# A recurrence over 64 positions, done position by position with the rotation folded into per-position weights

### What is the reference?

```python
h = layernorm(h + memory(h))
u = h @ Wi.T + bi                              # 128 real and 128 imaginary states
nu, theta, gamma = exp(params_log)
x[s] = u[s] + exp(-nu + 1j*theta) * x[s - 1]   # along the 64 positions of an image
y = concat(real(x), imag(x)) * gamma
h = layernorm(h + y @ Wo.T + bo)
```

### What does the change do?

The tile of the recurrent stage becomes one position of all 128 images. A first pass normalizes all eight blocks and stores the transposed features, twice (in both halves of the partitions), ordered by position. For each position the input and output weights are turned by that position's angle: ScalarE writes the cosine's part, GpSimd multiplies the sine's part for a group of eight positions at once and adds it, and TensorE transposes the input half. With these weights TensorE projects features straight to v, VectorE makes one step of the decay for the 128 images (256 elements a partition), and TensorE projects straight to features; the residual is a third matmul into the same sum. Groups of eight positions take the place of the blocks behind it. The rows of the result now stand position by position, so each output store writes pieces of 256 bytes.

```diff
-        wiT = sb("wiT", [P, 2, 2 * N], F32R)
-        decay = sb("decay_c", [N, IMG, SEQ])
+        KG = TILES
+        GROUPS = SEQ // KG
+        T_RING = 4 * KG
+        T = sb("T", [N, T_RING, 2, 2, D])
+        T_sin = sb("T_sin", [N, KG, 4 * D])
+        win = sb("win", [P, SEQ, N])
+        h2T = sb("h2T", [P, SEQ, 2, IMAGES // 2])
+        v_in = [sb(f"v_in{i}", [N, KG // 2, 2, IMAGES]) for i in range(2)]
+        ys = [sb(f"ys{i}", [N, KG, 2, IMAGES]) for i in range(2)]
...
             @block.gpsimd
...
+                for g in range(GROUPS):
+                    if g > 0:
+                        pool.wait_ge(q["table_ready"], g)
+                    pool.tensor_tensor(T_sin[:], spread(turned[:].rearrange("n o p d -> n (o p d)"), 1, KG),
+                                       spread(sin[:, g * KG:(g + 1) * KG], 2, 4 * D), ALU.mult
+                                       ).then_inc(q["table_sin"], 1)
+                    pool.wait_ge(q["table_sin"], g + 1)
+                    pool.wait_ge(q["table_cos"], (g + 1) * KG)
+                    lo = g * KG % T_RING
+                    t = T[:, lo:lo + KG].rearrange("n k o p d -> n k (o p d)")
+                    pool.tensor_tensor(t, t, T_sin[:], ALU.add).then_inc(q["table_ready"], 1)
...
             @block.tensor
...
+                def input_weights(g):
+                    pe.wait_ge(q["table_ready"], g + 1)
...
+                    for kk in range(KG):
+                        k = g * KG + kk
+                        last = nc.tensor.transpose(ps_w[:, kk * P:(kk + 1) * P],
+                                                   T[:, k % T_RING, 0].rearrange("n p d -> n (p d)"), ident[:])
...
+                def project_in(g, h):
...
+                            last = nc.tensor.matmul(ps_v[part][:, kk * IMAGES:(kk + 1) * IMAGES], win[rows, k, :],
+                                                    h2T[rows, k].rearrange("p r t -> p (r t)"),
+                                                    start=True, stop=True)
...
+                def project_out(g, h):
...
+                        nc.tensor.matmul(ps_y[g % 2][:, kk, :], h2T[:, k].rearrange("p r t -> p (r t)"),
+                                         half_id[:], start=True, stop=False)
+                        pe.wait_ge(q["ys_ready"], k + 1)
+                        for part in range(2):
+                            last = nc.tensor.matmul(ps_y[g % 2][:, kk, :], ys[g % 2][:, kk, part, :],
+                                                    T[:, k % T_RING, 1, part, :], start=False, stop=part == 1)
...
             @block.scalar
...
+                def table_cos(g, lo=0, hi=KG):
+                    if g >= 4 and lo == 0:
+                        act.wait_ge(q["y3_ps"], g - 3)
+                        act.wait_ge(q["table_ps"], 2 * (g - 3))
+                    for kk in range(lo, hi):
+                        k = g * KG + kk
+                        nc.scalar.activation(T[:, k % T_RING].rearrange("n o p d -> n (o p d)"),
+                                             ab[:].rearrange("n o p d -> n (o p d)"), ACT.Copy,
+                                             scale=cos[:, k:k + 1]).then_inc(q["table_cos"], 1)
...
+                def inputs(g, h):
+                    act.wait_ge(q["v_in_ps"], 2 * g + h + 1)
+                    if g > 0:
+                        act.wait_ge(q["ys_ready"], (g - 1) * KG + (h + 1) * (KG // 2))
...
+                            nc.scalar.activation(v_in[h][:, kk, part, :], ps_v[part][:, kk * IMAGES:(kk + 1) * IMAGES],
+                                                 ACT.Identity, bias=vb[:, part, k:k + 1]).then_inc(q["v_in_ready"], 1)
...
             @block.vector
...
+                def divide2(s, b):
+                    dve.wait_ge(q["root2"], b + 1)
+                    if b > 0:
+                        dve.wait_ge(q["h2T_ps"], b)
+                    norm2[b % 2].divide(nc, s, h2[:]).then_inc(q["h2_ready"], 1)
...
+                def step(k):
+                    g, kk = divmod(k, KG)
+                    dve.wait_ge(q["v_in_ready"], 2 * (k + 1))
...
+                    v.scalar_tensor_tensor(ys[g % 2][:, kk], before, rate[:, 0:1],
+                                           v_in[kk // (KG // 2)][:, kk % (KG // 2)],
+                                           ALU.mult, ALU.add).then_inc(q["ys_ready"], 1)
...
+                for g in range(GROUPS + 2):
+                    if g < GROUPS:
+                        for kk in range(KG):
+                            step(g * KG + kk)
+                    if 1 <= g <= GROUPS:
+                        center3(s, g - 1)
+                    if g >= 2:
+                        low(g - 2)
+                    if 1 <= g <= GROUPS:
+                        divide3(s, g - 1)
...
                 def store(b):
                     pool.wait_ge(q["result_ready"], b + 1)
-                    pool.dma_start(out[:, bass.ds(b * TILES, TILES), :], res[:]).then_inc(q["result_out"], 16)
+                    for r in range(2):
+                        pool.dma_start(by_position[r, :, b * TILES:(b + 1) * TILES, :], res[r * D:(r + 1) * D]
+                                       ).then_inc(q["result_out"], 16)
```

More of the change, by code:

```diff
@@ L1208, in recurrent @@
         z3 = sb("z3", [P, TILES, D])
-        h3 = sb("h3", [P, TILES, D])
-        norm2 = Norm(sb, "norm2")
+        norm2 = [Norm(sb, f"norm2{i}") for i in range(2)]
         norm3 = Norm(sb, "norm3")
[L1212 to L1218, removed]
+        ps_T = core.ps("ps_T2", [P, BLK], scope)
@@ new lines, in recurrent @@
+        ps_w = core.ps("ps_w", [P, BLK], scope)
+        ps_v = [core.ps(f"ps_v{i}", [N, HALF], scope) for i in range(2)]
+        ps_y = [core.ps(f"ps_y{i}", [P, TILES, D], scope) for i in range(2)]
+        names = """rec_in rec_cleared rec_params rec_rate rec_trig rec_prep rec_angle rec_step wi_ps rec_bcos table_sin
+            squares2 root2 h2_ready h2T_ps h2T_ready table_cos table_ready table_ps win_ready
+            v_in_ps v_in_ready ys_ready y3_ps z3_ready squares3 root3 h3_ready h3T_ps h3_high h3_stored"""
@@ L1219, in recurrent, with rows_of @@
         q = {n: core.sem(n) for n in names.split()}
+        PREP_AB, PREP_BIAS = 5, 9
+        def rows_of(b):
+            return H[:, b * TILES:(b + 1) * TILES, :]
         with nc.Block() as block:
@@ L1223, in _ @@
             def _(sp):
-                for i in range(2):
-                    sp.dma_start(wi_in[i * D:(i + 1) * D, :], ins["wiT"]).then_inc(q["rec_in"], 16)
-                for dst, name in ((bi, "bi"), (woT, "woT"), (plog, "plog")):
+                for dst, name in ((wi_in, "wiT"), (bi, "bi"), (woT, "woT"), (plog, "plog")):
                     sp.dma_start(dst[:], ins[name]).then_inc(q["rec_in"], 16)
@@ L1246, in _ @@
[L1246 to L1284, removed]
@@ L1288, in recurrent @@
-        FRONT, BACK = Norm.STEPS + 1, Norm.STEPS + 9
-        LOOPED = NBLK - 1
-        with nc.Block() as block:
+                pool.memset(y_start[:], 0.0).then_inc(q["rec_cleared"], 1)
+                pool.wait_ge(q["rec_prep"], PREP_AB)
+                pool.wait_ge(q["rec_trig"], 2)
+                for g in range(GROUPS):
[9 more added lines that the diff above has]
+                    pool.tensor_tensor(t, t, T_sin[:], ALU.add).then_inc(q["table_ready"], 1)
@@ L1294, in features_in @@
                     pe.wait_ge(q["h2_ready"], b + 1)
+                    if b >= 2:
+                        pe.wait_ge(q["h2T_ready"], b - 1)
+                    hold(pe, core.passed)
+                    ps = (ps_T, ps_w)[b % 2]
+                    for t in range(TILES):
+                        for i in range(2):
+                            last = nc.tensor.matmul(ps[i * D:(i + 1) * D, t * P:(t + 1) * P],
+                                                    h2[:, t, :], ident[:], start=True, stop=True)
@@ new lines, in features_in @@
+                    last.then_inc(q["h2T_ps"], 1)
+                def input_weights(g):
+                    pe.wait_ge(q["table_ready"], g + 1)
+                    if g > 0:
+                        pe.wait_ge(q["win_ready"], 2 * g)
+                    else:
+                        pe.wait_ge(q["h2T_ready"], NBLK)
+                    hold(pe, core.passed)
+                    for kk in range(KG):
+                        k = g * KG + kk
+                        last = nc.tensor.transpose(ps_w[:, kk * P:(kk + 1) * P],
+                                                   T[:, k % T_RING, 0].rearrange("n p d -> n (p d)"), ident[:])
+                        if kk in (KG // 2 - 1, KG - 1):
+                            last.then_inc(q["table_ps"], 1)
@@ new lines, in project_in @@
+                def project_in(g, h):
+                    n = 2 * g + h
+                    pe.wait_ge(q["win_ready"], n + 1)
+                    if n > 0:
+                        pe.wait_ge(q["v_in_ready"], KG * n)
+                    for kk in range(KG // 2):
```

(275 more changed lines are left out.)

86 lines of the change are left out of this document (23 added, 63 removed).

### What does the profiler show before the change?

One profiled execution on the slowest core, in us unless ns is written; L12 is line 12 of the kernel. 1 busy time (PEld: TensorE's weight loads), 2 busy tenths in 40 slices (PEclk: granted clock), 3 DMA queues, 4 the chain that ended last, 5 costly groups with the idle time before them and its releaser, 6 DMA issues. The chain is left out here.

```text
span 4954.7 us, 59814 instructions
## 1 busy us (share of the span) xinstructions
PE 4454.1 (90%) x19845; PEld 2178.1 (44%) x19845; DVE 4413.3 (89%) x12275; ACT 4054.5 (82%) x2624; POOL 356.1 (7%) x345
## 2 busy tenths in 40 slices
PE   4559999999999999999999999999999999533698
PEld 2324444444444444444444444444444444233354
DVE  6679999999999999999999999999999998577577
ACT  2249999999999999999999999999999999411011
POOL 0000000000000000000000000000000000112011
PEclk9999999999999999999999999999999999755799
DMA  5256667666766676667666766676667666100465
GB/s 129 75 126 160 156 158 176 154 158 159 172 162 159 155 176 160 159 161 177 158 156 160 175 164 156 157 178 159 157 160 173 157 159 160 33 0 0 150 246 182
DMA packets 229768, 739.54 MB, mean 149 GB/s; under 512 B 25249, under 2 KB 59378, under 8 KB 220114
## 3 DMA queue, kind: packets, MB, share of 16 engines
q1 hardware_dynamic: 205010, 649.20, 49.9%
q0 software_dynamic: 24192, 86.00, 10.5%
q10 hardware_dynamic: 256, 0.52, 0.1%
HBM read 698.92 MB, written 70.26 MB: 155 GB/s over the span
## 5 line engine op out<-in xcount | busy, mean ns | idle before, releaser
L903 PE MATMUL acc<-weight,table 128*128 128x512 f32 x7680 | 3392.6, 596 | 22.4 <-ACT weight L988 22.4
L1032 DVE TENSOR_TENSOR weight<-tile_a,tile_b 128x2048 f32<-128x2048 f32 x960 | 2212.8, 2305 | 132.9 <-DMA tile_a<-sT_all 61.0
L903 PEld LDWEIGHTS acc<-weight,table 128*128 128x128 f32 x7680 | 1436.2, 190 | 1701.1 <-issue 1643.7
L981 ACT ACTIVATE weight<-weight 128x2048 f32<-128x2048 f32 x960 | 1823.4, 1899 | 57.6 <-DVE weight L1032 55.2
L988 ACT ACTIVATE weight<-weight 128x2048 f32<-128x2048 f32 x960 | 1821.3, 1897 | 0.0
L903 PE MATMUL acc<-moved,table 128*128 128x512 f32 x512 | 230.3, 593 | 0.2 <-ACT moved L988 0.2
L1767 DVE SCALAR_TENSOR_TENSOR gated<-ps_h,nb,gateB 128x1024 f32<-128x1024 f32 x128 | 158.5, 1279 | 76.3 <-PE ps_h L1619 66.0
L1045 DVE MATCH_REPLACE8 rest<-listed,sims 128x64 f32<-128x64 f32 x1024 | 207.9, 216 | 0.0
L1049 DVE MATCH_REPLACE8 rest<-listed,rest 128x64 f32<-128x64 f32 x1024 | 202.5, 209 | 0.0
L142 ACT ACTIVATE norm_std<-norm_sumsq,eps 128x8 f32<-128x8 f32 x40 | 11.4, 299 | 233.5 <-DVE norm_sumsq L139 220.3
L1297 PE MATMUL ps_T<-ident,h 128*64 128x128 f32 x64 | 15.1, 418 | 188.6 <-DVE h L147 188.6
(11 more groups left out here) (221 smaller groups left out, 3722.1 us busy)
## 6 DMA issues: line engine op xcount, KB each, us to landing
tile_a<-sT_all SPq DMA_DIRECT2D x512, 512.0 KB, 8.3
tile_b<-sT_all SPq DMA_DIRECT2D x256, 512.0 KB, 8.5
moved<-sT_all SPq DMA_DIRECT2D x128, 512.0 KB, 7.5
moved<-sT_all POOLq DMA_DIRECT2D x128, 512.0 KB, 9.0
gateB<-gates_dram SPq DMA_DIRECT2D x64, 1024.0 KB, 5.7
sT_all<-sT SPq DMA_DIRECT2D x64, 512.0 KB, 5.7
rdenB<-rows_all SPq DMA_DIRECT2D x64, 512.0 KB, 13.1
table_sorted<-in_table SPq DMA_DIRECT2D x16, 1024.0 KB, 11.2
```

What stands on the lines that cost most here:

```text
L903: last = mm(acc[u % 2][:, cc], table[:, jp, i, low, :], buffer(u, d)[:, low, cc], start=c == 0, stop=c == CHUNKS - 1)
L981: a.activation(buffer(u, d)[:], buffer(u, d)[:], ACT.Prelu, alpha=STEEP).then_inc(q["bent"], 1)
L1032: v_.tensor_tensor(weight[n % RING][:], spread(tile_a[i % A_RING][:], 1, 2), tile_b[:, 2 * jp:2 * jp + 2], ALU.add).then_inc(q["sum_dve"], 1)
```

### How long did it take before?

| | |
|---|---|
| median time (lowest to highest) | 4961.36 us (4957.34 to 4961.75) |
| profiled execution: its time, its span | 4956.47 us, 4954.7 us |
| first vector operation of the recurrent stage, end of its last | 4290.4 us, 4618.5 us |
| from 4350 to 4400 us, busy of 50: PE, DVE, ACT, GpSimd | 14.02, 40.95, 5.12, 11.69 us |
| granted TensorE clock in that stretch | 0.50 |
| last output store issued | 4951.25 us |

### What happened to the run time?

New time over old: 0.9766, so faster.

| | before | after |
|---|---|---|
| median time | 4959.35 us | 4841.63 us |
| lowest to highest, four runs each | 4952.86 to 4961.75 us | 4837.33 to 4849.37 us |
| recurrent stage, first vector operation to end of the last | 328.1 us | 209.9 us |
| from there to the end of the span | 336.2 us | 340.3 us |

The ratio is 0.9766, with a 95% interval of 0.9749 to 0.9783: 2.3% faster, by 117.7 us. The profiled execution took 4842.08 us, with a span of 4840.0 us. The difference lies in the stage that was changed: 328.1 - 209.9 = 118.2 us; the stretch behind it got 4.1 us longer. The stage runs from 4289.87 to 4499.72 us of the span.

A forecast was written before the change was run, and what follows sets the result against it. VectorE's own order of work was taken to bound the recurrent stage: 40 + 88 + 20 + 47 = 195 us instead of 328, a gain of 133 us, less some 2 us for stores, giving 4830 us; range 4795 to 4880 us.

The forecast's parts named there:

- taking rotations and scans off it: Recurrent stage: removing the rotations and scans from VectorE, whose order of work sets the pace, shortens 328 us to 195 us.
- Taking the scans off VectorE: Recurrent stage: scans leave VectorE along with the rotations, together gaining 133 us; no separate size was given for the scans.
- 47 us of GpSimd's 75 us on VectorE's path: Recurrent stage: sixteen GpSimd multiplications of about 4.7 us make 75 us, of which 47 us delay VectorE.
- Which of VectorE's operations are held: Beside GpSimd's work: steps, centring, squaring and dividing are held; reductions and reads from PSUM are not.
- A group of eight positions: Regular part of the new stage: 11 us a group on VectorE, 88 us for eight groups.
- Eight steps: Within a group: each step of 256 elements takes 0.43 us plus about 0.03 us wait, eight of them 3.7 us.
- The wait for ScalarE's root: Within each group: VectorE waits 1.6 us for ScalarE's root.
- Bias, normalization and low half: Within each group: these VectorE operations take 5.7 us.
- The first pass: Start of the stage: eight normalizations, six operations of about 0.69 us each, plus transpose waits, 5 us a block, 40 us.
- filling and draining of the pipeline: Ends of the new stage: filling the pipeline and draining two groups, an estimate of 20 us.
- The output stores in 256-byte pieces: End of the kernel: storing the output in smaller pieces gives back some 2 us of the gain.
- The way to end slower: Recurrent stage: hand-overs don't overlap, a group costs 38.76 us, the stage 370 us, the time 5003 us; chance of slower 0.04.

### Why was the prediction right, and which of its terms were off?

**The main cause: VectorE no longer does the rotation.** The forecast was that the stage is paced by VectorE's own order of work, and that taking rotations and scans off it shortens the stage from 328 to 195 us. The kernel before with only the rotation's products and sums left out took 0.9765 of the time of the kernel before; the change took 0.9766. In that run the stage fell from 328.1 to 214.2 us, and VectorE's busy time by as much, while its idle time stayed as it was (first two rows of the table below). The measured gain of 117.7 us is about as large as what the rotation cost, 113.9 us of the stage. Some 17 us of these (an estimate: 2.1 us in each of eight blocks) were holds by GpSimd's own product of the old rotation, beside which one of VectorE's products took 3.36 us instead of 1.22.

| VectorE in the recurrent stage, us | stage | busy | not busy |
|---|---|---|---|
| kernel before | 328.1 | 244.0 | 84.1 |
| kernel before, rotation left out | 214.2 | 129.7 | 84.5 |
| changed kernel, GpSimd's two operations cut to an eighth | 165.1 | 109.4 | 55.7 |
| changed kernel | 209.9 | 154.8 | 55.1 |

Taking the scans off VectorE, the other half of that step, saved nothing. Two scans, one for each part, took 4.5 us of a block, and the eight steps that replace them take 4.60 us when GpSimd does not hold them. The scans in the kernel before:

```profile
4357.32 2.29 DVE L1438 TENSOR_TENSOR_SCAN yr<-decay_c,vr 128x1024 f32<-128x1024 f32 x1
4359.52 2.27 DVE L1438 TENSOR_TENSOR_SCAN yi<-decay_c,vi 128x1024 f32<-128x1024 f32 x1
```

**What the change earned beyond it went to GpSimd.** With GpSimd's two operations on the weights cut to an eighth of their elements, the stage of the changed kernel takes 165.1 us, 49 us less than the old order without its rotation: VectorE has 20 us less to do and is idle for 29 us less. At full length it takes 209.9 us: VectorE is busy 45.4 us longer and is idle no longer, so in sum GpSimd's price lies in longer operations on VectorE and not in waits. The forecast said that GpSimd and VectorE exclude each other when VectorE reads two operands from SBUF, and put 47 us of GpSimd's 75 us on VectorE's path; the run gives 44.8 us. The mechanism was right; that the size came so near is in part luck, as the 47 us were put down without a working, and GpSimd was busy 36.1 + 30.9 = 67.0 us with these operations, not 75.

Which of VectorE's operations are held was right too. During one addition on GpSimd, VectorE's sum that reads one operand from PSUM and its reduction kept their 0.69 us, and the centring, with two operands from SBUF, took 2.52 us:

```profile
4374.52 4.53 POOL L1248 TENSOR_TENSOR T<-T,T_sin 128x2048 f32<-128x2048 f32 x1 [5.76 <-ACT T L1358]
4375.63 0.69 DVE L1511 TENSOR_TENSOR z<-ps_y,rowb 128x512 f32<-128x512 f32 x1 [2.39 <-PE ps_y L1301]
4376.35 0.69 DVE L132 TENSOR_REDUCE norm_mean<-z 128x8 f32<-128x512 f32 x1
4377.08 2.52 DVE L134 SCALAR_TENSOR_TENSOR norm_centered<-norm_mean,z 128x512 f32<-128x512 f32 x1
```

The Trainium skill, page "SBUF — State Buffer", section "SBUF: two separate sides", says that VectorE operations with two SBUF inputs and GpSimd operations that read SBUF take a shared pair of ports exclusively, for the whole instruction. The trace agrees: the division that met GpSimd's addition took 4.75 us and ended 0.55 us after the addition did.

**A group of eight positions: 11 us forecast, 11.3 us measured on the mean** (4385.33 to 4441.98 us over five groups in the run with GpSimd cut short). Two of its terms were off and nearly cancel. Eight steps were put at 3.7 us and took 4.60, about 0.57 us a step instead of 0.46. The wait for ScalarE's root was put at 1.6 us in every group; it was 0.62, 2.17 and 0.62 us in the first three of these five groups and nothing in the last two, which met no work of GpSimd's and took 10.57 and 10.23 us. Bias, normalization and low half were met: 5.7 us forecast, 5.6 in the last of these groups.

**The first pass: 40 us forecast, 41.3 us measured** without the holds, from 4297.18 us to the end of its last division at 4338.52 us in the same run. Here too two misses cancel: the six operations of a block take 3.6 us and not 4.1, as one of them, the reciprocal, takes 0.2 us, and VectorE's operations for the angles, weights and biases, 4.75 us in all, had no term.

**The term that failed is the filling and draining of the pipeline: "an estimate of 20 us", measured 33 us.** It was given with no row under it, and it is 13 of the 15 us by which the stage came out longer than forecast. In the run with GpSimd cut short, the time from the last division of the first pass to the first step of the third group is 46.8 us; two groups at 11.3 us leave 24 us for filling. Draining, from the end of the last group's 11.3 us to the end of the stage, takes 9 us. VectorE's rows in the filling, with start, length, operation, and in brackets the wait and what ended it:

```profile
4348.10 0.48 DVE L1505 SCALAR_TENSOR_TENSOR ys<-y_start,rate,v_in 128x256 f32<-128x256 f32 x1 [9.58 <-ACT v_in L1376]
...
4352.45 2.25 DVE L1505 SCALAR_TENSOR_TENSOR ys<-ys,rate,v_in 128x256 f32<-128x256 f32 x4 [2.09 <-ACT v_in L1376]
4360.43 2.25 DVE L1505 SCALAR_TENSOR_TENSOR ys<-ys,rate,v_in 128x256 f32<-128x256 f32 x4 [5.74 <-ACT v_in L1376]
4367.76 2.25 DVE L1505 SCALAR_TENSOR_TENSOR ys<-ys,rate,v_in 128x256 f32<-128x256 f32 x4 [5.08 <-ACT v_in L1376]
4372.40 0.69 DVE L1511 TENSOR_TENSOR z<-ps_y,rowb 128x512 f32<-128x512 f32 x1 [2.39 <-PE ps_y L1301]
...
4384.22 0.20 DVE L145 RECIPROCAL norm_rstd<-norm_std 128x8 f32<-128x8 f32 x1 [8.23 <-ACT norm_std L142]
```

The first step waits 9.58 us for the last features, their weights, their projection and ScalarE's way out of PSUM, one after the other. The 8.23 us at the end are the first root, which stands in ScalarE's order behind two sets of inputs and two halves of the next cosine rows. TensorE's granted clock was 0.50 from 4350 to 4371 us, and from 4364 to 4371 us TensorE was busy throughout; how much of the filling the lower clock cost was not measured.

The sum in measured terms, the eight groups at 11.33 us: 41.3 + 90.6 + 33.2 + 44.8 = 209.9 us, instead of 40 + 88 + 20 + 47 = 195 us. The time came out 12 us above the 4830 us forecast and inside the range.

**The output stores in 256-byte pieces: some 2 us forecast.** From the issue of the last store to the end of the span it was 3.45 us (4951.25 to 4954.7 us) and is 5.26 us (4834.74 to 4840.0 us), for two stores instead of one. The whole stretch behind the stage is 4.1 us longer, but in the old kernel without its rotation, which keeps the old store, it is 3.1 us longer too. So that stretch does not price the stores.

**The way to end slower was that hand-overs don't overlap**, so that a group costs the old block's 38.76 us. It did not come true: groups under GpSimd's holds cost 18 to 20 us, and VectorE was busy for 16.65 us of them.

### What carries over to other kernels?

Work that is moved to GpSimd is not off VectorE's path if VectorE works on two SBUF operands meanwhile: here each hold cost about its length, and 67 us of GpSimd's work gave back 45 us of the gain. An engine that is busy for 8% of the span can matter, so look for operations of a known length that are suddenly several times as long, and see what the other engine did just then. For a stage that is rebuilt as a pipeline, trace the first and last two rounds by their waits, as was done for the regular round; here the mean regular round was met within 0.3 us, with two terms that cancel, and the ends were missed by 13 us.

### What did the runs show that had not been expected?

The granted TensorE clock fell behind long waits for the held division, but not for as long each time. In the changed kernel TensorE was idle for 5.44 us ahead of the transposes at 4392.20 us and for 5.55 us ahead of those at 4410.40 us; both wait for a division that GpSimd holds. Behind the first idle stretch the clock was 0.51 for four microseconds, that is 1.2 GHz instead of 2.4, and 1.00 again from 4396 us. Behind the second it stayed at 0.50 up to 4470 us, 20 us beyond GpSimd's last addition, although TensorE was busy for all of the last 16 us of that (4454 to 4470 us):

```profile
4392.00:4396.00 4.00, 3.80 (x24) 3.04 (x24) 3.90 (x3) 1.01 (x1) 3.52 (x1) 0.51 0.02 4
4396.00:4400.00 4.00, 2.91 (x28) 2.80 (x26) 3.37 (x8) 2.34 (x9) 0.00 (x0) 1.00 0.00 0
4404.00:4408.00 4.00, 0.85 (x8) 0.61 (x6) 3.34 (x3) 2.22 (x6) 2.79 (x1) 1.00 0.00 0
4408.00:4412.00 4.00, 1.60 (x8) 1.25 (x8) 4.00 (x2) 0.00 (x0) 3.92 (x2) 0.70 0.02 4
4412.00:4416.00 4.00, 4.00 (x27) 3.56 (x25) 3.58 (x5) 1.14 (x2) 1.72 (x1) 0.50 0.00 0
```

The columns are stretch, its length, then busy time and instructions of TensorE, its weight loads, VectorE, ScalarE and GpSimd, the granted clock, DMA share and GB/s. The holds on the division are not all there is to it: with only GpSimd's addition cut short, the transposes at 4414.38 us waited only 1.78 us for a division of 0.96 us, and the clock was 0.50 from 4416 to 4432 us all the same. What decides how long it stays low is not shown by these runs.

The clock's own price is small here. Two groups of the changed kernel with the same VectorE work took 18.20 us at 0.88 and 20.37 us at 0.50, while TensorE's busy time rose from 11.55 to 18.24 us: most of the lost speed fell into time in which TensorE would have waited.
